# A two-layer audio tower on one core: loops of attention and of the expert mixes written out, key lows of the selection moved off VectorE

## What was changed

Attention: all three loops go, and 16 runs x 16 chunks stand in the code, with constant semaphore targets and addresses. Selection: the turns are written out; TensorE takes the highs away from PSUM with one more matmul (minus the identity), ScalarE writes the lows from there, and VectorE has no part in the keys; the key banks are doubled, the next chunk's rows are turned a chunk ahead, VectorE takes the values two chunks behind, and nine loads of small weights move from ScalarE's queue to SyncE's. Mixes: written out, and run up to the largest count of tiles that can be filled, 39 and 71.

```diff
@@ attention, every engine
                 def run(b, h):
-                    for c in range(4):
+                    for c in range(NKC):
                         step(b, h, c, c % 2)
-                    with engine.Fori(0, (NKC - 4) // 2) as i:
-                        step(b, h, i * 2 + 4, 0)
-                        step(b, h, i * 2 + 5, 1)
-
-                for h in range(H1):
-                    run(0, h)
-                with engine.Fori(1, B) as b:
+
+                for b in range(B):
                     for h in range(H1):
                         run(b, h)
@@ selection
-        psK = ps("psK", [P, H1, KC])
+        psK = ps("psK", [P, 2, H1, KC])
+        minus_r = sb("minus_r", [P, P], F32R)
@@ selection, SyncE: after load_next(5)
+                sp.dma_start(wraw[:, 0, :], a["L1_attn_Wq"]).then_inc(qo_in, 16)
+                for side in range(2):
+                    for copy in range(2):
+                        sp.dma_start(wraw[:, 3 + side, copy * DH1:(copy + 1) * DH1],
+                                      a["L1_attn_Wo"][:, side * DH1:(side + 1) * DH1]).then_inc(qo_in, 16)
+                for h in range(H1):
+                    for part in (slice(0, 64), slice(64, P)):
+                        sp.dma_start(K.bq2[part, h:h + 1], column(a["L1_attn_bq"][h * DH1:(h + 1) * DH1])).then_inc(qo_in, 16)
@@ selection, VectorE
-                        for h in range(H1):
-
-                            dve.wait_ge(key_highs, c * H1 + h + 1)
-                            cols = ds(c * KC + h * KEYS, KC)
-                            dve.scalar_tensor_tensor(K.keys[64:P, cols], psK[64:P, h, :], bk2[64:P, h:h + 1],
-                                                     K.keys[64:P, cols].bitcast(F32), ALU.add, ALU.subtract).then_inc(key_lows, 1)
...
                 for f in range(2):
-                    with dve.Fori(0, TURNS // 2) as half:
-                        steps.turn(half, 1)
+                    for it in range(f * (TURNS // 2), (f + 1) * (TURNS // 2)):
                         for s in range(4):
-                            chunk(half + f * (TURNS // 2), f, s)
-                    steps.end(TURNS // 2)
+                            chunk(it, f, s)
+                            if it * 4 + s >= 2:
+                                keep_values(it * 4 + s - 2)
                     choose(f)
+                keep_values(CHUNKS - 2)
+                keep_values(CHUNKS - 1)
@@ selection, ScalarE
+                def low(c):
+                    for h in range(H1):
+                        act.wait_ge(highs_taken, c * H1 + h + 1)
+                        act.activation(K.keys[64:P, c * KC + h * KEYS:c * KC + h * KEYS + KC], psK[64:P, c % 2, h, :], ACT.Identity,
+                                       bias=bk2[64:P, h:h + 1]).then_inc(key_lows, 1)
...
+                turned(0)
+                for c in range(CHUNKS):
+                    if c + 1 < CHUNKS:
+                        turned(c + 1)
+                    if c > 0:
+                        low(c - 1)
                     for h in range(H1):
                         act.wait_ge(keys_ready, c * H1 + h + 1)
-                        act.activation(K.keys[:, ds(c * KC + h * KEYS, KC)], psK[:, h, :], ACT.Identity,
+                        act.activation(K.keys[:, c * KC + h * KEYS:c * KC + h * KEYS + KC], psK[:, c % 2, h, :], ACT.Identity,
                                        bias=bk2[:, h:h + 1]).then_inc(key_highs, 1)
@@ selection, TensorE
+                def take_high(c):
+
+                    for h in range(H1):
+                        pe.wait_ge(key_highs, c * H1 + h + 1)
+                        pe.matmul(psK[:, c % 2, h, :], minus_r[:], K.keys[:, c * KC + h * KEYS:c * KC + h * KEYS + KC],
+                                  start=False, stop=True, skip_group_check=True).then_inc(highs_taken, 1)
...
+                turn_rows(0)
+                for c in range(CHUNKS):
+                    if c + 1 < CHUNKS:
+                        turn_rows(c + 1)
+                    if c > 0:
+                        take_high(c - 1)
+                    pe.wait_ge(embT_copied, c + 1)
+
+                    pe.wait_ge(key_lows, (c + 1) * H1)
+                    for h in range(H1):
+                        pe.matmul(psK[:, c % 2, h, :], wk2[:, h, :], embT[:, c % 2, :], start=True, stop=False, skip_group_check=True).then_inc(keys_ready, 1)
@@ mixes
-            turns = tiles // RING
-            MARKS = 3 if last else 0
+            full = (top * N + E * (P - 1)) // P
+            assert full <= tiles
...
-                    with pe.Fori(1, turns - 1) as it:
-                        turn(it * RING, it, False, False)
...
+                    turn_rows(0)
+                    for t in range(full):
+
+                        pe.wait_ge(rowsT_copied, t + 1)
+                        if t + 1 < full:
+                            turn_rows(t + 1)
+                        first_product(t)
+                        if t >= 2:
+                            second_product(t - 2)
+                    second_product(full - 2)
+                    second_product(full - 1)
```

More of the change, by code:

```diff
@@ L296, in select_and_project @@
         key_highs, key_lows, values_done = sem("key_highs"), sem("key_lows"), sem("values_done")
+        minus_set, highs_taken = sem("minus_set"), sem("highs_taken")
         rows_chosen = sem("rows_chosen")
@@ L325, in _ @@
                     load(c)
-                for c in range(4, HALF + 4):
+                load_next(4)
+                load_next(5)
+                sp.dma_start(wraw[:, 0, :], a["L1_attn_Wq"]).then_inc(qo_in, 16)
[6 more added lines that the diff above has]
+                        sp.dma_start(K.bq2[part, h:h + 1], column(a["L1_attn_bq"][h * DH1:(h + 1) * DH1])).then_inc(qo_in, 16)
+                for c in range(6, HALF + 4):
                     load_next(c)
@@ L362, in _ @@
                 dve.nop().then_inc(chunks_reduced, 2)
-                dve.nop().then_inc(key_lows, H1)
                 dve.nop().then_inc(values_done, 2)
@@ L366, in _ @@
                 steps.mark(dve.tensor_copy(K.ident_r[:], ident))
+                dve.tensor_scalar(minus_r[:], ident, -1.0, None, ALU.mult).then_inc(minus_set, 1)
                 def chunk(it, f, s):
@@ L378, in chunk, with keep_values @@
                             dve.wait_ge(chunks_reduced, c + 3)
-                        for h in range(H1):
-                            dve.wait_ge(key_highs, c * H1 + h + 1)
-                            cols = ds(c * KC + h * KEYS, KC)
-                            dve.scalar_tensor_tensor(K.keys[64:P, cols], psK[64:P, h, :], bk2[64:P, h:h + 1],
-                                                     K.keys[64:P, cols].bitcast(F32), ALU.add, ALU.subtract).then_inc(key_lows, 1)
+                def keep_values(c):
                         dve.wait_ge(values_ready, c + 1)
                         dve.tensor_tensor(K.values[:, :, ds(c * SUB, SUB), :].rearrange("p h t e -> p t h e"),
-                                          psV[:, s % 2, :].rearrange("p (t h e) -> p t h e", t=SUB, h=H1),
+                                          psV[:, c % 2, :].rearrange("p (t h e) -> p t h e", t=SUB, h=H1),
                                           bv_all[:].rearrange("p (h e) -> p h e", h=H1)[:, None].to_broadcast([P, SUB, H1, DH1]),
@@ L425, in _ @@
                     load(s, s)
[L426 to L430, removed]
-                for h in range(H1):
-                    for part in (slice(0, 64), slice(64, P)):
-                        act.dma_start(K.bq2[part, h:h + 1], column(a["L1_attn_bq"][h * DH1:(h + 1) * DH1])).then_inc(qo_in, 16)
                 act.wait_ge(weightT_ready, 2)
@@ L439, in _, with turned @@
                 act.activation(wvT[:], psT[:, 0, 2 * D:3 * D], ACT.Copy).then_inc(weightT_copied, 1)
-                def chunk(c, s, ahead):
-                    act.wait_ge(embT_ready, c + 1)
-                    act.activation(embT[:, s % 2, :], psT[:, s % 2, :], ACT.Copy).then_inc(embT_copied, 1)
-                    if ahead:
-                        load(c + 4, s)
+                def low(c):
[3 more added lines that the diff above has]
+                                       bias=bk2[64:P, h:h + 1]).then_inc(key_lows, 1)
+                act.nop().then_inc(key_lows, 2 * H1)
+                def turned(c):
+                    act.wait_ge(embT_ready, c + 1)
+                    if c >= 2:
+                        act.wait_ge(values_ready, c - 1)
+                    act.activation(embT[:, c % 2, :], psT[:, c % 2, :], ACT.Copy).then_inc(embT_copied, 1)
+                    if c + 4 < CHUNKS:
+                        load(c + 4, c % 4)
+                turned(0)
[4 more added lines that the diff above has]
+                        low(c - 1)
                     for h in range(H1):
                         act.wait_ge(keys_ready, c * H1 + h + 1)
-                        act.activation(K.keys[:, ds(c * KC + h * KEYS, KC)], psK[:, h, :], ACT.Identity,
```

(112 more changed lines are left out.)

## What the kernel has to compute

```python
# selection: of each block of 128 tokens, the 16 with the highest score
scores = jnp.einsum('bsd,d->bs', x, W[0]) + b[0]            # x: (8, 4096, 128)
_, top_idx = jax.lax.top_k(scores.reshape(B, 32, 128), 16)
h = jnp.take_along_axis(x, sel_idx[:, :, None], axis=1)     # (8, 512, 128)
...
# layer 0: retention, then a mixture of 8 experts, top 1
# layer 1: cross attention of the 8 x 512 tokens with 128 videos of 64 frames, 2 heads of 64
logits = jnp.einsum('avhd,bthd->abhvt', k, q) / math.sqrt(HEAD_DIM)
weights = jax.nn.softmax(logits, axis=3)                    # over the 64 frames of each video
attn = jnp.einsum('avhd,abhvt->abhtd', v, weights).reshape(...).mean(axis=0)
h = h + attn @ Wo.T + bo
# layer 1: a mixture of 8 experts, top 2, with a layer norm of each expert's output
h = jax.nn.relu(xf @ w1[e] + b1[e]) @ w2[e] + b2[e]
y = _layernorm(xf + h, gamma[e], beta[e])
```

## Where the time went without the edit

| | before |
|---|---|
| median of 3 runs | 2435.55 us |
| profiled execution | 2435.53 us, span 2433.7 us |
| mean granted TensorE clock | 0.925 |
| PE busy | 2099.7 us (86%) |
| DVE busy | 2015.6 us (83%) |
| ACT busy | 1887.0 us (78%) |
| POOL busy | 1593.7 us (65%) |
| DMA | 88.69 MB, mean 36 GB/s |

### Profiler output for the unedited kernel

The page is one execution under the profiler, slowest core; times in us unless marked ns, Lnnn a source line. Parts: engine busy times, 40 slices in busy tenths (PEclk is TensorE's granted clock), DMA queues, the critical chain, the costliest instruction groups (busy, mean ns, idle before and its releaser), DMA issues. The chain is left out here.

```text
span 2433.7 us, 49640 instructions
## 1 busy us (share of the span) xinstructions
PE 2099.7 (86%) x12135; PEld 1447.8 (59%) x12136; DVE 2015.6 (83%) x3447; ACT 1887.0 (78%) x6240; POOL 1593.7 (65%) x1721
## 2 busy tenths in 40 slices
PE   4651495957999999999999999999999999968993
PEld 2330375844666666666666666666666666567883
DVE  5958884127999999999999999999999999845664
ACT  2343454547999999999999999999999999847773
POOL 4667323754777777777777777777777777726774
PEclk9875695988999999999999999999999999967997
DMA  6410003540000000000000000000000000033555
GB/s 224 150 31 0 1 1 100 162 113 1 0 1 1 0 1 0 0 0 0 0 0 0 1 0 0 1 0 0 1 0 0 0 0 0 0 90 112 156 154 157
DMA packets 80013, 88.69 MB, mean 36 GB/s; under 512 B 22832, under 2 KB 56752, under 8 KB 77872
## 3 DMA queue, kind: packets, MB, share of 16 engines
q1 hardware_dynamic: 61248, 66.12, 9.2%
q0 software_dynamic: 8192, 16.87, 2.4%
q10 hardware_dynamic: 10480, 4.73, 0.7%
HBM read 74.01 MB, written 13.68 MB: 36 GB/s over the span
## 5 line engine op out<-in xcount | busy, mean ns | idle before, releaser
L1951 POOL TENSOR_TENSOR attend_weights<-attend_weights,attend_scales 128x512 f32<-128x512 f32 x1024 | 1048.3, 1046 | 446.6 <-DVE attend_scales L1863 446.6
L1840 DVE TENSOR_REDUCE attend_maxima<-attend_psL 128x16 fp32r<-128x1024 f32 x512 | 621.0, 1213 | 7.9 <-PE attend_psL L1762 7.9
L1911 ACT ACTIVATE attend_turned<-attend_psT 128x512 f32<-128x512 f32 x1024 | 551.8, 593 | 7.1 <-PE attend_psT L1781 4.7
L1857 DVE TENSOR_REDUCE attend_sums<-attend_weights 128x12 f32<-128x768 f32 (+1 forms) x512 | 550.7, 1076 | 3.3 <-ACT attend_weights L1894 3.2
L1781 PE MATMUL attend_psT<-consts,attend_weights 128*128 128x128 f32 x4096 | 533.4, 273 | 2.0 <-POOL attend_weights L1951 0.9
L1781 PEld LDWEIGHTS attend_psT<-consts,attend_weights 128*128 128x128 f32 x4096 | 476.2, 140 | 55.3 <-POOL attend_weights L1951 7.7
L1794 PE MATMUL attend_psA<-attend_turned,attend_chunk_values 128*64 128x512 f32 x2048 | 496.3, 605 | 0.8 <-ACT attend_turned L1911 0.8
L1761 PE MATMUL attend_psL<-keys,attend_q_high 128*128 (+1 forms) x1024 | 466.8, 456 | 14.6 <-ACT attend_weights L1905 12.5
L1762 PE MATMUL attend_psL<-keys,attend_q_low 128*128 (+1 forms) x1024 | 406.8, 397 | 0.0
L1897 ACT ACTIVATE attend_weights<-attend_weights 128x512 f32<-128x512 f32 x512 | 325.1, 635 | 82.5 <-DVE attend_weights L1850 72.5
L1761 PEld LDWEIGHTS attend_psL<-keys,attend_q_high 128*128 128x128 f32 x1024 | 192.3, 188 | 289.1 <-issue 201.8
(11 more groups left out here) (332 smaller groups left out, 2679.1 us busy)
## 6 DMA issues: line engine op xcount, KB each, us to landing
moe2mix_w_tile<-in_L_ffn_w_dram SPq DMA_DIRECT2D x72, 256.0 KB
select_xbuf<-in_x_dram SPq DMA_DIRECT2D x16, 1024.0 KB, 4.6
moe1mix_w_tile<-in_L_ffn_W_dram SPq DMA_DIRECT2D x40, 256.0 KB
select_emb<-L_attn_video_embeds_dram ACTq DMA_DIRECT2D x16, 256.0 KB, 4.2
moe2back_back<-result SPq DMA_DIRECT2D x8, 512.0 KB, 7.2
normed<-moe2route_normed SPq DMA_DIRECT2D x4, 520.0 KB, 7.8
normed<-moe1route_normed SPq DMA_DIRECT2D x4, 512.0 KB, 4.6
crossnorm_back<-result SPq DMA_DIRECT2D x8, 256.0 KB, 4.5
```

Source lines behind the costliest of these rows:

```text
L1840: dve.tensor_reduce(maxima[:, both, :].rearrange("p j v -> p (j v)"), psL[:, both, :].rearrange("p j (v f) -> p (j v) f", f=FR), X, ALU.ma ...
L1857: dve.tensor_reduce(sums[:].rearrange("p j v -> p (j v)")[:, left], weights[:].rearrange("p j (v f) -> p (j v) f", f=FR)[:, left], X, ALU. ...
L1911: act.activation(turned[:, parity, :, j * P:(j + 1) * P], psT[:, j % 2, :].rearrange("p (k q) -> p k q", k=SUB), ACT.Copy).then_inc(turned ...
L1951: pool.tensor_tensor(w, w, scales[:, s, :, None].to_broadcast([P, VC, FR]), ALU.mult).then_inc(normalised, 1)
```

## Expected

Attention, some 1,560 us of the 2,433.7 us span, was taken as bound by VectorE. The sum was 2435.5 - 32 (attention) - 27 (selection) - 12 (mixes), about 2365 us, range 2338 to 2392 us.

## On the chip

The kernel now needs 2.2% less time.

| | before | changed |
|---|---|---|
| median | 2436.76 us (8 runs) | 2382.38 us (8 runs, 2376.61 to 2384.54) |
| ratio, 95% interval | | 0.9776 [0.9765, 0.9788] |
| span of the profiled execution | 2433.7 us | 2380.7 us |

A forecast was written before the change was run, and what follows sets the result against it.

The forecast's parts named there:

- all three terms: Savings forecast by stage: attention -32 us, selection -27 us, both mixes together -12 us.
- VectorE's pace in attention: Attention's inner loop: all 256 chunks at 5.90 instead of 5.99 us, 0.09 us on about 230, saving 21 us.
- The outer loop's turns: Attention: each of seven outer turns drains the pipeline, ScalarE waiting up to 1.7 us for issue; removing them saves some 11 us.
- Selection: Key work leaves VectorE; the rest on VectorE and GpSimd ends near 99 us instead of 126 us, -27 us, all on the path.
- Mixes: Both mixes: one tile fewer each, about 2.3 us apiece, and no gaps at loop turns, up to 1.04 us; -12 us.
- The case against: Straight code fetched too slowly: 0.4 us lost in each of 256 attention chunks, 102 us, giving 2467 us; slower 0.04.

## Looking back

### Why the prediction was right, and where its terms were off

The kernel went from 2436.76 to 2382.38 us, -54 us; forecast were -70 us and 2365 us, with 2338 to 2392 us as the range. Direction and range held; all three terms came out smaller than forecast. The terms:

**The main cause is VectorE's pace in attention, and it was forecast.** The engine is busy nearly without a break there, and a chunk took it 5.99 us in looped code and 5.90 us in the chunk written out ahead of the loop. Forecast were 21 us from running all chunks at the second pace. Measured: 5.90 us inside every run of 16 chunks, and with the loops put back on VectorE alone attention is 20.8 us longer (1550.3 against 1529.5 us; the whole kernel 17.6 us, 2399.95 us), while putting them back on TensorE, ScalarE and GpSimd changes nothing (1529.6 us). What costs is not the turn of the loop: straight code for 32 chunks with register targets still takes 5.99 us per chunk. It shows as a gap of 0.120 us instead of 0.035 us between a maximum and the subtraction that waits for it. The subtraction has two waits, and in register code the instruction that makes the second target carries the first wait, so it can run only once the maximum has ended; the trace has it in the gap in 248 chunks. A target in a register alone is not the cost: the reciprocal's single wait for VectorE's own sum has one too, and its gap is 0.035 us in both kernels. No run parts the register instruction from the order of the two waits; looped code with the waits the other way round, so that the register instruction carries the one long fulfilled, was not run.

**The outer loop's turns: about the right size, unclear cause, and in part luck.** Forecast were 11 us from ScalarE's waits for issue, up to 1.7 us, at seven turns; the loop turns back only six times, and the six waits of the kernel before, 9.7 us, were all of them. Attention lost 29.6 us in all, of which writing it out gave 20.0 us, so 9.6 us are left for them. But the changed kernel with all of attention's loops put back took 1549.5 us in attention, not 1559.1 us, and ScalarE never waited for issue. The stall had gone without attention being written out. It is not the coincidence with VectorE's turn: in the kernel before, with VectorE written out, it grew to 1.9 to 2.1 us. It is not how far into ScalarE's program the loop lies, as far as that was tried: 128 or 255 instructions more ahead of it left it at 1.6 to 1.8 us. The rest of the change, selection and mixes, removed it by a way that these runs do not show. The prediction's step, that each turn of the outer loop drains the pipeline, was read from a stall that the same loops do not show in the changed kernel.

**Selection: -27 us forecast, -19.3 us measured; this is a term that was mis-sized.** The failing step is that what is left should end near 99 us, with GpSimd's share put at 12 products of 4.7 us: its 16 gathers of chosen rows, 1.25 us each in a row, and its wait for the row indices were left out. VectorE ended at 105.1 us, and the next stage began only at 111.6 us. 45 us of work and waits for keys left VectorE, but GpSimd closes the stage, and it did so before: it stands 10.5 us for the row indices (10.8 us before), because its first gathers lie between its products, and from its first gather to the end of its last it works almost without a break, 88.2 to 128.0 us before and 69.1 to 108.7 us now, 39.7 and 39.6 us. So only what comes ahead of the first gather could be gained. VectorE left its first eight chunks at 49.9 instead of 70.4 us: the 15.6 us that it stood for the first keys and some 12 us of work on keys were gone, and a part came back as waits for GpSimd's products (18.0 us in the whole selection). The second eight, which it passed 3.4 us faster, did not bring the end of the gathers forward. Moving the first gathers two chunks later brought VectorE's last choice of rows 9.0 us forward and the next stage 3.8 us. Also, VectorE's two products that overlap GpSimd's took 5.6 and 6.3 us, not 4.7 us as before and 2.3 us alone. The Trainium skill ("SBUF — State Buffer", Terms) says that these two engines take turns at one pair of ports and that the loser waits for the whole instruction. The trace agrees: VectorE's product that starts at 78.86 us, while GpSimd's runs from 78.49 to 83.02 us, ends at 85.16 us, 2.1 us behind it. What was saved in the selection passes on whole: with the old selection alone put back the kernel took 2403.29 us, 20.9 us more.

**Mixes: -12 us forecast, -5.9 us measured; the other mis-sized term.** One tile fewer in each was right. The gaps at loop turns were not on the path. GpSimd's groups in the second mix of the changed kernel:

```profile
L1409 POOL DMA_INDIRECT result<-moe2mix_result,moe_target x70 | 69.2, 989 | 21.3 <-issue 14.9 <-ACT moe2mix_result L1495 6.4
L1402 POOL DMA_INDIRECT moe2mix_rows<-normed,moe_source x63 | 61.2, 971 | 26.2 <-issue 13.7 <-DVE moe2mix_scale L1536 12.5
```

A gather and a scatter per tile are 0.97 + 0.99 us, and with up to 0.3 us of waiting for issue before each, up to 2.56 us; the tiles came every 2.46 us before and every 2.45 us after. VectorE's 1.04 us at a turn was slack, and its waits for landed scatters rose from 28.4 to 41.8 us as its waits for issue fell from 8.7 to 1.9 us. So each mix lost one tile, about 2.4 us, and 0.5 us more. This is argued from the traces; no kernel was run for it.

**The case against was sound to name and did not occur.** Straight code that can't be fetched in time was priced at 102 us. The instruction queues moved 2.6 MB instead of 1.0 MB, and in attention ScalarE's waits for issue were gone; only TensorE's weight loads still show such waits, 398.7 us for logits and values against 390.2 us before.

### What to carry to other kernels

Where an engine is busy without a break, look at the gaps between its own dependent instructions in looped and in written-out stretches of the same code. An instruction with two waits on register targets cost 0.085 us here, because a register instruction stood between it and the result that it needed; one with a single such wait cost nothing. It counted only on the engine that set the pace: with the loops left on the other three, attention had the same length. Take work off a saturated engine only as far as its neighbour allows, and ask who closes the stage: here the neighbour's own 40 us of work at the end did not shrink, and what VectorE saved beside it brought nothing. A gap at a loop's turn on an engine that waits for a queue anyway is no gain.

### What was not expected of the hardware

- A turn of a loop can cost nothing or up to 2 us. Bodies (counted in the programs) of 977, 329 and 203 instructions (TensorE, ScalarE, VectorE) turned without a wait in one program; bodies of 2467, 843 and 489 cost each of the engines 1.4 to 1.9 us a turn; and the 329 of ScalarE cost 1.6 to 2.1 us in another program, at three places. Why is open.
- Stalls of one engine at the turns cost attention about 9.6 us with VectorE looped (1559.1 against 1549.5 us) and 13.6 us with VectorE written out (1543.1 against 1529.5 us). The stalls themselves were longer in the second, 11.5 against 9.7 us in all; why is open.
- With 256 chunks of straight code per engine, 220 of the 255 distances between chunks of VectorE were 5.90 us, within 0.03 us. The second chunk of each run, which holds one instruction more, took 6.56 us (6.65 us with register targets), and 17 others took 6.0 to 6.2 us.
